# One-hots of a step's destinations: four one-tensor operations of 128 columns in place of one two-tensor operation of 512

## The diff under test

In the normal path of layers 1 to 3 the one-hot is written by four `tensor_scalar` operations, each of which compares the row of numbers with one column of the destinations. It writes the same values. Layer 4's call of the old helper (L2043) and those of a path that these inputs don't take stay.

```diff
+            def step_onehots(g):
+
+                for j in range(TILES):
+                    ins = V.tensor_scalar(onehot[g.slot][:, j * WINDOW:(j + 1) * WINDOW], iota_f[:, :],
+                                          dst_rel[:, bass.ds(g.n * TILES + j, 1)], None, ALU.is_equal)
+                return ins
+
...
                     if g:
-                        dst_onehots(onehot[g.slot][:, :], dst_rel, g.n * TILES).then_inc(s_oh, 1)
+                        step_onehots(g).then_inc(s_oh, 1)
...
                         dve.wait_ge(s_agg, L * G + g.n + 1)
-                        dst_onehots(onehot[g.slot][:, :], dst_rel, g.n * TILES).then_inc(s_oh, 1)
+                        step_onehots(g).then_inc(s_oh, 1)
```

## The program it belongs to

```python
def _layer_core(h, src, dst, ...):
    # layer 1: messages are filtered by a two-layer function of the edge's attributes
    msg = h[src] * f
    agg = jax.ops.segment_sum(msg, dst, num_segments=N)
    # layer 2: the sum of the neighbours
    neighbor_sum = jnp.zeros_like(x).at[dst].add(x[src])
    # layer 3: products of both ends, divided by a norm of the degrees
    msg = (self_term[src] + feat[src] * feat[dst] @ W2) / norm
    agg = jax.ops.segment_sum(msg, dst, num_segments=N)
```

## Baseline

| | |
|---|---|
| time, median of 3 runs | 6806.51 us (6802.82 to 6809.55) |
| time of the profiled execution | 6810.0 us |
| its span | 6808.1 us |
| mean granted clock of TensorE | 0.788 |
| PE busy | 4811.7 us (71%) |
| VectorE (DVE) busy | 4544.0 us (67%) |
| GpSimd (POOL) busy | 4625.4 us (68%) |
| ScalarE (ACT) busy | 3302.1 us (49%) |
| share of the chain of waits: gathers on POOL, their DMA | 16%, 16% |

### Profiler output for the unedited kernel

The page is one execution under the profiler, slowest core; times in us unless marked ns, Lnnn a source line. Parts: engine busy times, 40 slices in busy tenths (PEclk is TensorE's granted clock), DMA queues, the critical chain, the costliest instruction groups (busy, mean ns, idle before and its releaser), DMA issues.

```text
span 6808.1 us, 117280 instructions
## 1 busy us (share of the span) xinstructions
PE 4811.7 (71%) x29174; PEld 3508.9 (52%) x29174; DVE 4544.0 (67%) x14141; ACT 3302.1 (49%) x10964; POOL 4625.4 (68%) x3991
## 2 busy tenths in 40 slices
PE   3777677777666656777787467778885777777774
PEld 2555555555555535544432354444575666666663
DVE  7788888888766564444556644555556888888884
ACT  1444444444444436555554322222235777777771
POOL 3677777777777617777771377777505888888880
PEclk9878878778888756788896578888757788888785
DMA  1422222222222112232220223322113444444443
GB/s 44 129 50 50 49 49 49 50 49 49 48 48 47 40 31 63 62 63 62 61 59 23 74 63 64 66 62 61 43 30 51 53 51 53 51 51 51 53 48 115
DMA packets 415473, 376.95 MB, mean 55 GB/s; under 512 B 216186, under 2 KB 319878, under 8 KB 414700
## 3 DMA queue, kind: packets, MB, share of 16 engines
q0 software_dynamic: 215616, 129.75, 17.2%
q1 hardware_dynamic: 195408, 240.44, 11.0%
q10 hardware_dynamic: 3926, 0.89, 0.1%
HBM read 307.43 MB, written 63.33 MB: 54 GB/s over the span
## 4 chain that ended last, share of the span: by engine, by line
DMA 28%; PE 23%; POOL 21%; issue 16%; DVE 7%; ACT 2%; DVEq 1%; SPq 1%; POOLq 0%; ACTq 0%
POOL gath L860 16%; DMA gath<-table,idx 16%; DMA acc<-aggT,to_idx 10%; PE ps L2217 7%; POOL acc L920 5%; PE ps L2291 2%; PE ps L2306 2%; PE ps L2309 2%; DMA aggT<-acc_cells 1%; DMA table<-work 1%; PE ps L2171 1%; PE ps L2203 1%; PE ps L2458 1%; PE ps L2457 1%; PE ps L2188 1%
## 5 line engine op out<-in xcount | busy, mean ns | idle before, releaser
L860 POOL DMA_INDIRECT gath<-table,idx x3156 | 3284.9, 1041 | 1188.3 <-issue 1104.4
L920 POOL DMA_INDIRECT acc<-aggT,to_idx x796 | 1246.3, 1566 | 517.5 <-ACT aggT L1221 289.4
L2217 PE MATMUL ps<-onehot,gath 128*64 128x128 f32 x3184 | 545.1, 327 | 505.2 <-DMA gath<-table,idx 504.3
L1755 DVE TENSOR_SCALAR work<-iota_w,hT 128x32 bf16<-128x32 f16 (+11 forms) x2400 | 578.3, 302 | 294.3 <-PE ps L2309 291.5
L2217 PEld LDWEIGHTS ps<-onehot,gath 128*64 128x64 f32 x3184 | 438.5, 166 | 563.6 <-DMA gath<-table,idx 560.1
L2217 PE MATMUL ps<-onehot,hT 128*64 128x128 f32 x3128 | 526.8, 324 | 250.2 <-DVE hT L1648 212.6
L1156 ACT ACTIVATE cells_h<-ps 128x384 bf16<-128x384 f32 x1200 | 559.4, 480 | 289.0 <-PE ps L2291 286.8
L1621 DVE TENSOR_TENSOR onehot<-iota_f,dst_rel 128x512 f32<-128x512 f32 x988 | 673.1, 681 | 0.0
L1743 DVE TENSOR_SCALAR hT<-hT,part_no 125x1280 bf16<-125x1280 f16 x240 | 139.6, 582 | 777.2 <-PE ps L2291 551.4
L2217 PEld LDWEIGHTS ps<-onehot,hT 128*64 128x64 f32 x3128 | 426.2, 166 | 351.1 <-DVE hT L1648 271.4
L1063 ACT ACTIVATE idx<-src_f 128x4 int32<-128x4 f32 (+1 forms) x789 | 158.4, 201 | 915.6 <-DMA gath<-table,idx 910.1
(11 more groups left out here) (326 smaller groups left out, 11147.7 us busy)
## 6 DMA issues: line engine op xcount, KB each, us to landing
hT<-cell_rows SPq DMA_DIRECT2D x240, 312.5 KB
gath<-table,idx POOLq DMA_INDIRECT x3156, 2.6
hT<-in_edge_attr SPq DMA_DIRECT2D x390, 128.0 KB
aggT<-cell_dst SPq DMA_DIRECT2D x100, 384.0 KB
acc<-zeros SPq DMA_DIRECT2D x104, 125.0 KB
acc<-aggT,to_idx POOLq DMA_INDIRECT x796, 3.2
table<-work SPq DMA_DIRECT2D x100, 125.0 KB
aggT<-acc SPq DMA_DIRECT2D x100, 125.0 KB
```

Of the source, the lines that this page charges most:

```text
L860: nc.gpsimd.indirect_dma_start(out=gath[g.slot][:, j * D:(j + 1) * D], out_offset=None, in_=table[L][:, :], in_offset=bass.IndirectOffsetO ...
L920: nc.gpsimd.indirect_dma_start(out=acc[j][:, :], out_offset=bass.IndirectOffsetOnAxis(ap=to_idx[g.slot][:, j:j + 1], axis=0), in_=total[g. ...
L1755: ins = V.tensor_scalar(dst_cell[q % RING][:, e * WMAX:e * WMAX + w], iota_w[:, 0:w], dst_slot[:, c:c + 1], None, ALU.is_equal)
L2217: ins = T.matmul(to, rows[:, j * D:(j + 1) * D], onehot[slot][:, j * WINDOW:(j + 1) * WINDOW], start=(j == 0), stop=(j == TILES - 1))
```

## Expected

Gathers were taken to pace layers 1 to 3, with VectorE's extra 0.25 us a step hidden in waits. Of 77 us of gather delays under the one-hot, half was to reach the end, about 40 us less: 6768 us, range 6700 to 6850.

## Timing with the edit

The edit cost 0.69% of the run time.

The kernel with the change took 6858.42 us (median of 4 runs, 6847.47 to 6863.0), the kernel before, run beside it, 6808.03 us: ratio 1.0069, 95% interval 1.0057 to 1.0082, so 50 us slower. The profiled execution is the shortest of the four, so its span, 6845.5 us for 6808.1, is only 37.4 us longer.

A forecast was written before the change was run, and what follows sets the result against it.

The forecast's parts named there:

- the gathers pace layers 1 to 3: Layers 1 to 3: GpSimd's gathers set the pace, about 1.25 us each, four a step.
- VectorE spends 0.25 us more a step: One-hot on VectorE: four 128-column operations take about 0.85 us, where the next operation started 0.60 us after the old one's start.
- its wait of 0.73 us for rows: VectorE before L1648, layer 1: waits 0.73 us a step for gathered rows, into which the longer one-hot fits.
- short one-tensor pieces hold a gather up less: Gathers beside the one-hot: long delays begin under two-tensor VectorE operations; four short one-tensor ones should delay them less.
- 77 us under the one-hot: Gather delays put under L1621: 27 us in layer 1, 50 us in layers 2 and 3; about 40 us saved.
- the 306 us of all delays: All gathers: 3284.9 us busy where 3156 x 0.944 would be 2979; the excess is delays.
- the sum's silent term: Gather delays under VectorE operations other than the one-hot: the forecast's gain gave their change no entry.
- The way to slower that was named: Pieces of 0.31 us without overlap, 1.24 for 0.60 us; some 0.15 us of 391 layer 1 steps shows; slower 0.24.

## Afterwards

### Why the prediction was wrong

The forecast was 6768 us, 40 us faster; measured were 6858 us, 50 us slower.

The main cause: in layer 1 four pieces occupy VectorE 0.78 us where one operation did 0.60, and the sort's long two-tensor operations behind them begin about 0.15 us later against the gathers that GpSimd starts. More gathers now begin just inside such an operation, and a gather that does is often held to its end, or to the end of a whole run of them: 522 of the 540 gathers of layer 1 that took over 1.0 us ended 0.81 to 0.83 us after the end of a two-tensor operation with both inputs in SBUF, the core's working memory. That lengthened layer 1's gathers by 62.7 us and the layer by 62.3 us; with layer 1 alone changed the kernel was 84 us slower, and 81 us slower with four two-tensor pieces of the same length.

Point by point:

- That the gathers pace layers 1 to 3: right. In each layer the change in the gathers' busy time and in the layer's length agree within 0.4 us (+62.7 and +62.3, -5.6 and -5.6, -14.9 and -15.0).
- That VectorE spends 0.25 us more a step, and that this fits into its wait of 0.73 us for rows: the price was close, 0.18 us measured. It fitted too, as VectorE's wait for gathered rows ahead of the message did not shrink: 109.9 us before and 121.3 us after between 600 and 1700 us of the span. But the wait was also taken to make the longer work harmless, and there the argument failed, as said below. The Trainium skill's page "SBUF — State Buffer", section "Who interferes with whom", says that a VectorE instruction with two SBUF inputs contends with a GpSimd instruction that reads SBUF. The trace agrees for these gathers, which read their indices there: 1.38 us late where one began 0.02 us inside the sort's three multiplications by the edges' weights, which run back to back.
- That short one-tensor pieces hold a gather up less, and that of 77 us under the one-hot about half reaches the end: right in kind, and close in size. Gathers that met the one-hot lost 83.4 us in the three layers before (17.9 in layer 1, where 27 were put, and 65.5 in the two others, where 50 were) and 21.7 us after. Of the 306 us of all delays the prediction placed 160 in layer 1 and 100 in the others, which leaves 46 out; the trace has 194 and 112. Whether the kind or the shortness does it is not separated in layers 2 and 3; in layer 1 four short two-tensor pieces brought 17.9 us down to 5.4, and the one-tensor ones to 2.7. With layers 2 and 3 alone changed the kernel was 37 us faster (ratio 0.9948, interval 0.9931 to 0.9964).
- The step that failed is the sum's silent term, that gathers' delays under all other VectorE operations stay, put at nothing without a reason: the 0.73 us of slack was read as if a later VectorE operation cost nothing. The slack hides the work from VectorE's own schedule, but not the new meeting times with GpSimd. In layer 1 that term measured 78 us: all delays rose by 62.7 us, while those under the one-hot fell by 15.2. Of the sort's operations, delays under the three multiplications by the weights went from 25.2 to 74.2 us, under the one of 0.98 us that selects the counts so far from 38.8 to 51.8, and under the two that form the fields from 14.8 to 23.5.
- The way to slower that was named, 6865 us, came near the time by luck: it rested on pieces of 0.31 us without overlap and on steps in which VectorE is late. Pieces start 0.20 us apart. That one-tensor pieces hold gathers up much is not borne out: 120 gathers of layer 1 met one and lost 2.7 us in all, against 17.9 us for 70 that met the old operation.

What stays open: the loss depends on the place of the one-hot in a way that was measured, not derived. The same 0.2 us cost 84 us in the old place, 110 us with one of the four pieces further back, and 9 us ahead of the message that multiplies the gathered rows. No run made the one-hot longer without cutting it in four. It was not tried to remove the sort's long operations or to break up their run, which would test the hold directly. And why layer 1 gained 63 us of delay in one profiled execution and 82 us in another with the same code for it is known only in part: the first was 11 us quicker than the median of its kernel, the second 3 us.

### What to carry to other kernels

Where GpSimd's gathers pace a stage, slack on VectorE is not free: any change of length moves its long operations against the gathers, and what a gather loses under one is paid in full. Whether that is a loss or a gain depends on where the gathers then fall. Price a change there by the gathers' busy time by stage, taken before and after, and apply it only where that falls: this one is worth 37 us faster in layers 2 and 3, and 84 us slower in layer 1. The two parts together, the change as it stands, cost 50 us. Long two-tensor operations back to back beside gathers are the first thing to look at.

### What the runs showed of the hardware

- A gather that began 0.02 us inside the first of three back-to-back two-tensor operations was held through all three: 1.38 us in the mean of 39. It ended about 0.82 us after the last. One that began 0.12 to 0.14 us ahead of the first was not held at all (42 before), nor was one 0.06 to 0.08 us ahead (22 with the pieces ahead of the message).
- The start inside such a run doesn't decide alone how long the gather is held. At 0.198 to 0.211 us behind the run's start it lost 0.23 us in all 41 cases of the kernel before, but 1.2 us in seven of eight at 0.200 to 0.207 us with the two-tensor pieces. At 0.399 to 0.409 us it lost 0.03 us there (11 cases), at 0.413 to 0.461 us 0.94 to 0.99 us in the kernel after (9 cases), and at 0.467 to 0.479 us nothing with the old operation ahead of the message. What else decides wasn't tested.
- Some one-tensor operations hold gathers as well. In layers 2 and 3 of the kernel before, 101 of the 331 gathers over 1.0 us ended 0.81 to 0.83 us after the end of one from f16 to bf16. Here, with layers 2 and 3 alone changed, a gather beside four of them was 0.68 us late, with no other VectorE operation under way:

```profile
3483.71 1.09 DVE L1762 TENSOR_SCALAR work<-iota_w,hT 128x480 bf16<-128x480 f16 x4
3483.99 1.63 POOL L860 DMA_INDIRECT gath<-table,idx  x1 [0.30 <-issue]
```

- Four 128-column f32 comparisons start 0.20 us apart in the two-tensor kind and about 0.2 us in the one-tensor kind, so at this width the one-tensor kind saves VectorE next to nothing (0.80 and 0.78 us for four).
